# Four graph layers on one core: the end of layer 0 in another order, and layer 3's first products moved into the division of layer 2's sums

### What does this kernel compute?

```python
# layer 0: GCN with degree normalisation
h = x @ W;  out = relu(segment_sum(h[row] * dinv[row] * dinv[col], col) + b)
# layer 1: GraphConv, edge weights w
out = segment_sum(x[src] * w, dst) @ W_rel.T + b_rel + x @ W_root.T
# layer 2: attention, 4 heads of 64: softmax of leaky_relu(es[src] + ed[dst]) over each dst
out = segment_sum(alpha * z[src], dst)
# layer 3: edge weights w again
out = relu(segment_sum((x @ W3)[src] * w, dst) + b3)
```

### What was edited?

1. GpSimd clears `big1` after layer 1's second tile instead of after layer 0's last aggregate.
2. SyncE loads adjacency tiles 0 and 1 for layer 1 before it stores tile 24.
3. The blocks of layer 1's tile 0 (`first_dense`) are put between the transposes and `relate` of layer 0's last steps, in four portions; they use `out_banks[1]`, so layer 1's tiles swap banks.
4. In the loop of division, up to two blocks of layer 3's products are issued at each step from step 5 on, between `turn_sums` and `turn_x_next`. By the schedule's rule 23 blocks of tile 0 and 20 of tile 1 come in the loop, none of tile 2. Layer 3 rotates through three PSUM banks in place of two.

```diff
+        banks3 = [banks[4], banks[5], banks[2]]
+        blocks3, taken3 = {t: [] for t in range(NT + 3)}, [0] * len(banks3)
+        for step in range(NT + 3):
+            for j, begin in enumerate((5, 8, 12)):
+                while step >= begin and taken3[j] <= step - 5 and len(blocks3[step]) < PAIR:
+                    blocks3[step].append((j, taken3[j]))
+                    taken3[j] += 1
...
+            for t in range(NT - 1):
+                store_a(t)
+            sp.wait_ge(s_wz, 1)
+            sp.wait_ge(s_wTc, 2)
+            sp.wait_ge(b_h, NT)
+            sp.wait_ge(a_stored[0], 16)
+            load_a(slots1[0], 0, a1_loaded[0])
+            sp.wait_ge(a_stored[1], 16 * (NT // 2))
+            load_a(slots1[1], 1, a1_loaded[1])
+            store_a(NT - 1)
...
-            pool.wait_ge(c_dense, nswb * NT)
-            pool.sem_inc(held, 1)
+            pool.wait_ge(e1["dense"], 2)
             G.memset(big1[:, 0:2 * NPAD], 0.0)
             G.memset(big1[:, 2 * NPAD:], 0.0).then_inc(acc_clear, 1)
...
+            def first_dense(blocks):
+                for b in blocks:
+                    pe.wait_ge(e0["y"], b + 1)
+                    ins = mm(out_banks[1][:, 0:D], slots1[0][:, b, :], ybuf[:, b, :], start=(b == 0), stop=(b == NT - 1),
+                             skip_group_check=True)
+                return ins
...
+                if t == NT + 1:
+                    first_dense(range(4, 7))
                 if 2 <= t <= NT + 1:
                     turn_x_next(e0, t - 2, e0["xn"])
+                if t == NT:
+                    pe.wait_ge(a1_loaded[0], 16)
+                    pe.wait_ge(e0["u"], NT - 1)
+                    first_dense(range(0, 4))
+                elif t == NT + 1:
+                    first_dense(range(7, 10))
+            first_dense(range(10, NT)).then_inc(e1["dense"], 1)
...
-            pe.wait_ge(e0["res"], NT)
             pe.wait_ge(s_wz, 1)
             for t in range(NT + 2):
-                if t < NT:
-                    dense(t, out_banks[t % 2], slots1, a1_loaded, e0["y"], e1, e1["u"])
+                if 1 <= t < NT:
+                    dense(t, out_banks[(t + 1) % 2], slots1, a1_loaded, e0["y"], e1, e1["u"])
...
+                for j, b in blocks3[t]:
+                    if b == 0:
+                        pe.wait_ge(a3_loaded[j], 16)
+                    pe.wait_ge(e2["y3"], b + 1)
+                    mm(banks3[j][:, 0:D], slots3[j][:, b, :], ybuf[:, b, :], start=(b == 0), stop=False, skip_group_check=True)
                 if 2 <= t <= NT + 1:
                     turn_x_next(e2, t - 2, e2["xn"])
...
             for t in range(NT):
-                dense(t, out_banks[t % 2], slots3, a3_loaded, e2["y3"], e3, e3["u"])
+                dense(t, banks3[t % 3], slots3, a3_loaded, e2["y3"], e3, e3["u"], buffers=3, taken=taken3[t] if t < 3 else 0)
```

More of the change, by code:

```diff
@@ L336, in _, with load_a, store_a @@
             nswb = sp.value_load(nswb_i[0:1, 0:1], min_val=1, max_val=MOST)
-            for t in range(NT):
+            def load_a(slot, t, loaded):
+                sp.dma_start(slot.rearrange("p b d -> p (b d)"), atab[t]).then_inc(loaded, 16)
+            def store_a(t):
                 sp.wait_ge(c_wad, nswb * (QUADS * (t + 1)) + QUADS)
@@ L340, in _ @@
                 sp.dma_start(atab[t], aw[t % 2].rearrange("p b d -> p (b d)")).then_inc(a_stored[t % 2], 16)
-            def load_a(slot, t, loaded):
-                sp.dma_start(slot.rearrange("p b d -> p (b d)"), atab[t]).then_inc(loaded, 16)
-            for t in range(NT):
-                s = t % 4
[L347 to L353, removed]
+            for t in range(NT - 1):
[8 more added lines that the diff above has]
+            store_a(NT - 1)
+            for t in range(2, NT):
+                s = t % 4
+                if t == 2:
                     sp.wait_ge(c_oh, nswb * (2 * NT) + 2)
@@ L356, in _ @@
                 elif t == 3:
+                    sp.wait_ge(a_stored[0], 16 * (NT - NT // 2))
                     sp.wait_ge(s_srcs, 48)
@@ L897, in _ @@
                     dve.wait_ge(e1["dense"], k + 1)
-                    V.tensor_tensor(u2[:, k % 2, :], out_banks[k % 2][:, 0:D], x_sb[:, k, :], ALU.add).then_inc(e1["u"], 1)
+                    V.tensor_tensor(u2[:, k % 2, :], out_banks[(k + 1) % 2][:, 0:D], x_sb[:, k, :], ALU.add).then_inc(e1["u"], 1)
                     dve.wait_ge(e1["u"], k + 1)
@@ L1056, in _ @@
                 dve.wait_ge(e3["dense"], t + 1)
-                V.tensor_tensor(u, out_banks[t % 2][:, 0:D], bias[:, 2, :], ALU.add).then_inc(e3["u"], 1)
+                V.tensor_tensor(u, banks3[t % 3][:, 0:D], bias[:, 2, :], ALU.add).then_inc(e3["u"], 1)
                 dve.wait_ge(e3["u"], t + 1)
@@ L1220, in _, with dense @@
                     pe.wait_ge(c_dig, nswb * (2 * (t + 1)) + 2)
+                if t == NT + 1:
+                    first_dense(range(4, 7))
                 if 2 <= t <= NT + 1:
                     turn_x_next(e0, t - 2, e0["xn"])
-            def dense(t, bank, slots, loaded, yready, e, uready):
+                if t == NT:
[5 more added lines that the diff above has]
+            first_dense(range(10, NT)).then_inc(e1["dense"], 1)
+            def dense(t, bank, slots, loaded, yready, e, uready, buffers=2, taken=0):
                 s = t % 4
                 pe.wait_ge(loaded[s], 16 * (t // 4 + 1))
-                if t >= 2:
-                    pe.wait_ge(uready, t - 1)
-                for b in range(NT):
+                if t >= buffers:
+                    pe.wait_ge(uready, t - buffers + 1)
+                for b in range(taken, NT):
                     if t == 0:
                         pe.wait_ge(yready, b + 1)
-                    ins = mm(bank[:, 0:D], slots[s][:, b, :], ybuf[:, b, :], start=(b == 0), stop=(b == NT - 1))
+                    ins = mm(bank[:, 0:D], slots[s][:, b, :], ybuf[:, b, :], start=(b == 0), stop=(b == NT - 1),
+                             skip_group_check=True)
                 ins.then_inc(e["dense"], 1)
```

### What did one profiled run look like?

The page is one execution under the profiler, slowest core; times in us unless marked ns, Lnnn a source line. Parts: engine busy times, 40 slices in busy tenths (PEclk is TensorE's granted clock), DMA queues, the critical chain, the costliest instruction groups (busy, mean ns, idle before and its releaser), DMA issues.

```text
span 1777.1 us, 37754 instructions
## 1 busy us (share of the span) xinstructions
PE 1588.4 (89%) x13731; PEld 1296.0 (73%) x13731; DVE 1186.3 (67%) x2739; ACT 511.2 (29%) x996; POOL 514.9 (29%) x540
## 2 busy tenths in 40 slices
PE   5779999999998999999778888888888777999998
PEld 4568787878885888888646666666666556888887
DVE  9788999999998122222279999999999876121111
ACT  0432232323231000000245555555555454000000
POOL 0032121211113000000077777777777600000000
PEclk9989999999999999999869999998998979999999
DMA  8912212121215244443144444444444421444440
GB/s 215 57 41 82 112 79 115 79 115 79 115 79 227 78 141 143 159 159 130 49 111 112 113 112 114 111 114 111 113 112 113 97 112 38 160 165 170 172 169 14
DMA packets 81220, 203.71 MB, mean 115 GB/s; under 512 B 42635, under 2 KB 57327, under 8 KB 71439
## 3 DMA queue, kind: packets, MB, share of 16 engines
q1 hardware_dynamic: 60047, 141.94, 25.5%
q0 software_dynamic: 20992, 59.37, 12.7%
HBM read 153.00 MB, written 53.57 MB: 116 GB/s over the span
## 4 chain that ended last, share of the span: by engine, by line
PE 57%; POOL 15%; DVE 13%; issue 12%; ACT 1%; DMA 1%; DVEq 1%; POOLq 0%; SPq 0%; ACTq 0%
PE bank L1232 30%; POOL ring L469 15%; PE bank L1176 9%; PE bank L1168 5%; PE bank L1161 2%; PE bank L1194 2%; DVE work L801 2%; PE bank L1318 1%; PE bank L1240 1%; DVE big L814 1%; DMA ring<-attention_rows,work 1%; PE bank L1134 1%; ACT work L590 1%; PE bank L1185 1%; DVE stats L819 1%
## 5 line engine op out<-in xcount | busy, mean ns | idle before, releaser
L469 POOL DMA_INDIRECT ring<-attention_rows,work x420 | 398.7, 949 | 150.0 <-issue 147.3
L1232 PE MATMUL bank<-big,ring 128*128 128x256 f32 x1250 | 273.0, 379 | 0.9 <-DVE x_sb L839 0.9
L1232 PE MATMUL bank<-big 128*128 128x256 f32 x1250 | 272.9, 379 | 0.0
L1232 PEld LDWEIGHTS bank<-big,ring 128*128 128x128 f32 x1250 | 236.5, 190 | 33.4 <-DVE x_sb L839 1.7
L1232 PEld LDWEIGHTS bank<-big 128*128 128x128 f32 x1250 | 236.6, 190 | 31.7
L1318 PE MATMUL bank<-work,ring 128*65 128x48 f32 x3360 | 236.7, 231 | 9.7 <-ACT work L590 8.6
L1318 PEld LDWEIGHTS bank<-work,ring 128*65 128x65 f32 x3360 | 225.8, 146 | 18.2 <-ACT work L590 16.2
L1176 PE MATMUL bank<-big 128*128 128x256 bf16 x1875 | 209.0, 273 | 0.9
L1176 PEld LDWEIGHTS bank<-big 128*128 128x128 bf16 x1875 | 181.4, 98 | 25.3 <-ACT big L512 4.6
L590 ACT ACTIVATE work<-work 128x960 f32<-128x960 f32 x84 | 161.5, 1923 | 84.3 <-DVE work L988 84.3
L1057 DVE TENSOR_TENSOR u<-bank,bias 128x256 f32<-128x256 f32 x25 | 10.6, 425 | 211.4 <-PE bank L1232 211.4
(11 more groups left out here) (214 smaller groups left out, 1979.2 us busy)
## 6 DMA issues: line engine op xcount, KB each, us to landing
adjacency<-big SPq DMA_DIRECT2D x25, 1600.0 KB, 5.2
ring<-adjacency SPq DMA_DIRECT2D x25, 1600.0 KB, 6.9
big<-adjacency SPq DMA_DIRECT2D x25, 1600.0 KB, 7.3
ring<-attention_rows,work POOLq DMA_INDIRECT x420
edge_rows<-edge_list SPq DMA_DIRECT2D x1, 4983.0 KB
x_sb<-in_x SPq DMA_DIRECT2D x1, 3072.0 KB
out_x<-xnT SPq DMA_DIRECT2D x24, 128.0 KB, 4.4
work<-attention_rows SPq DMA_DIRECT2D x168, 1.1 KB
```

What stands on the lines that cost most here:

```text
L469: G.indirect_dma_start(out=rows[0:EP, s, c, 0:ZG], out_offset=None, in_=ztab[:, :], in_offset=bass.IndirectOffsetOnAxis(ap=idx[:, g, c:c + ...
L1232: ins = mm(bank[:, 0:D], slots[s][:, b, :], ybuf[:, b, :], start=(b == 0), stop=(b == NT - 1))
```

### What were the times without the change?

| what | before |
|---|---|
| median of 3 runs | 1779.27 us (1779.17 to 1781.78) |
| profiled execution, its own time | 1778.9 us |
| its span | 1777.1 us |
| mean granted TensorE clock | 0.962 of full |
| PE (TensorE matmul) busy | 1588.4 us, 89% |
| DVE (VectorE) busy | 1186.3 us, 67% |
| ACT (ScalarE) / POOL (GpSimd) busy | 511.2 / 514.9 us |
| chain that ended last, by engine | PE 57%, POOL 15%, DVE 13%, issue 12% |
| chain, `dense` (L1232) | 30% |
| `dense` matmuls | 2500 records, 545.9 us |

### Faster or slower?

Run time went down by 1.5%.

The changed kernel takes 1752.35 us (median of 4 runs, 1751.21 to 1753.45) against 1779.22 us for the kernel before in the same measurement. The ratio is 0.9846 with a 95% interval of 0.9829 to 0.9863, so 26.9 us less. The profiled execution took 1751.32 us.

A forecast was written before the change was run, and what follows sets the result against it. The prediction took PE to be full in layers 1 and 3, and VectorE to set the division's pace with PE near its limit. 1779.3 - 8.8 (end of layer 0) - 16 (division, net) = 1754.5 us, range 1748 to 1763 us.

The forecast's parts named there:

- the clearing stretches normalise, and TensorE waits for that: End of layer 0: normalise takes 4.42 and 3.43 us while GpSimd clears, 0.41 us afterwards; PE waits for it.
- both slow normalises count: End of layer 0: clearing later takes about 4.0 and 3.0 us off VectorE's chain.
- 8.8 us at the end of layer 0: Passage to layer 1: with later clearing and early blocks, layer 1's first tile ends 8.8 us sooner.
- 581.3 us: Predicted end of layer 1's first tile, instead of 590.15 us, counted from the end of relate at about 561.5 us.
- two blocks in a step of the division bring it to the limit of TensorE: Loop of division: PE comes to about 2.4 us a step, estimated 0.15 us more for each of 20 steps, 3 us.
- 18.8 - 3, rounded to 16: Division and layer 3: 43 blocks of 0.44 us, 18.8 us, leave layer 3; less 3 us of longer steps, net 16 us.
- 0.88 us of blocks in 0.82 us of idle time: Division step: two blocks set against PE's idle time, putting PE at about 2.4 us a step.
- the worst case: Division: TensorE's clock stays at half, 48 us more, about 1799 us; chance of slower by over 0.2% was 0.02.

### Why was the prediction right, and which terms were off?

The main cause of the 26.9 us: TensorE, full inside layers 1 and 3, was given their products in two places where it had waited, and one of these waits was itself made shorter. Moving 43 blocks of layer 3 into the loop of division alone made 1761.51 us out of 1778.96, 17.45 us. The other 9.2 us came at the end of layer 0: there a memset on GpSimd had held up the normalise that TensorE waited for, and moving this memset alone brought layer 1's second tile 6.56 us forward; early loads and early blocks did the rest. The forecast was 1754.5 us, about 2.1 us above what was measured: both mechanisms were right, and each of the two gains came out larger than stated.

- **Forecast: the clearing stretches normalise, and TensorE waits for that.** It held. With the clearing alone moved behind layer 1's second tile, normalise fell from 4.42 to 0.41 us and layer 1's second tile came 6.56 us sooner after the same `relate`. In the whole change with the clearing put back, the kernel took 1758.10 us, 5.75 us more. The forecast that both slow normalises count, the one of 4.42 us and the one of 3.43 us, held too. Where the clearing was put back it cost 6.35 us: 4.0 us of waiting for the first, 1.75 us from the next `relate` to the transpose that needs the second, and 0.6 us in the transpose and blocks behind, at half clock. The 1.75 us have two causes that lie over each other: the second normalise ended at 571.15 us, and a `relate` of 3.78 us in place of 1.98 ended together with it. Which of the two would have cost how much alone was not measured; normalise by itself would have held the transpose nearly as long. This `relate` followed 4.1 us in which TensorE was idle, and the granted clock was 0.50 from 567 to 572 us; in the changed kernel, with a wait of 1.66 us in place of 4.1, it was 1.00 from 560 to 580 us. The page "SBUF — State Buffer" of the Trainium skill, section "Who interferes with whom", says that GpSimd and VectorE share a port pair, that the forms of `tensor_scalar` that use both ports contend for it, and that the later one waits for the whole instruction of the earlier; the trace agrees: each of the five slow rows, 3.43 to 4.42 us long, in the kernel before, the changed one and the one with the clearing put back, ends 0.14 to 0.16 us after a memset that had begun before it.
- **Forecast: 8.8 us at the end of layer 0.** The mechanism held, the size was 1.0 us too small: 9.80 us from `relate` to the second tile, start to start, and 9.2 us by the medians. The term that was mis-sized was the sum of the rows' durations. A row's duration runs to the modelled end of its last matmul, and the next matmul starts before that: `relate`, 1.98 us long, was followed 1.82 us later (563.79 to 565.61), and the transpose of 0.38 us by a block after 0.22 us (565.61 to 565.83). Three `relate` of 2.0 us were counted and took 5.24 us from start to start, two transposes of 0.4 us took 0.44 us, and the 25 blocks 10.81 in place of 11.0 us. The terms as the forecast names them also add up to 581.5 us and not to its 581.3 us.
- **Forecast: two blocks in a step of the division bring it to the limit of TensorE, 0.15 us more in each of 20 steps, 3 us.** These 3 us did not come. The step stayed at 2.38 us and the loop grew by 0.59 us, so the gain was 18.28 - 0.59 = 17.7 us in the trace where 18.8 - 3, rounded to 16, were forecast. The 0.15 us came from no row; the forecast's own count, 0.88 us of blocks in 0.82 us of idle time, gives 0.06 us. And that count has the same mistake as above: from start to start `turn_sums` takes 0.25 us, two blocks 0.86 to 0.87, the transpose 0.27 and the product 0.87, 2.25 us of a step of 2.37, whereas durations and idle times gave 2.4. With three blocks in a step, tried in the changed kernel, this count gives 2.68 us, and 2.68 us were measured: 0.30 us more for a block of 0.43 us, so 0.13 us had been free. The page "Perfetto Trace Analysis" of the Trainium skill, section "Identifying the Most-Contended Engine", says that busy time of matmuls is a poor measure of TensorE's headroom and advises to judge it by the share of weight loads, beside the share of peak arithmetic. The trace agrees: in two windows of the changed loop PE reads 10.00 of 10 us busy and its weight loads 7.89 and 7.91, while about 0.12 us of each step were still free; with three blocks in a step, and nothing free, PE reads the same 10.00 and the weight loads 8.63 to 8.72.
- **Forecast of the worst case: TensorE's clock at half through the division, 48 us more.** It did not happen: the granted clock is 1.00 in the windows from 1446 to 1476 us of the changed kernel. Only the first steps ran below it, as before the change: 0.50 in the first 10 us of the changed loop and 0.62 in the next 4, against 0.61 in the first 10 us of the loop before.
- **Not taken apart.** The early loads of the tiles were not tried without the early blocks. The first block ran at 565.83 us right behind the transpose, without idle time, so tile 0 was in place; what a later load would have cost was not measured. An estimate from the trace of the kernel before: its load of tile 0 was issued at 559.88 us, and loads of this kind took 6.9 us to land (median of 25), which gives 566.8 us, so the blocks could have begun about 1 us later.

### What carries over to other kernels?

Where two engines alternate in a loop and one sets the pace, count the other's room from start to start of its rows, and fill it with work from a stage that this engine bounds: here each of 43 blocks of 0.44 us moved into the loop was worth about 0.41 us (17.45 us in all), with 2.25 us of work in a step of 2.37, and each of 19 further ones about 0.15 us by the traces, a gain that the measured times alone don't separate from their spread. A clearing on GpSimd is not free merely because GpSimd is idle: put it where no engine waits for VectorE's results. And before a slow row is charged to a slower clock, look whether another wait would have ended at the same time.

### What did the runs show of the hardware that was not expected?

- The half-clock spells of the loop before cost nothing, because VectorE set the pace: a step of 2.62 us (transposes at 1455.24 and 1457.86 us) was followed by one of 2.13 us (1459.99), 4.75 us for two, which is twice 2.375. In the changed loop, with PE full, the granted clock was 1.00 in every window from 1440 us on.

```profile
1455.24 0.69 PE L1185 MATMUL bank<-ident,x_sb 128*128 128x128 f32 x2 [0.83 <-DVE x_sb L825]
1455.72 1.91 PE L1376 MATMUL bank<-w_sb,xnT 128*128 128x256 f32 x4
...
1457.86 0.63 PE L1185 MATMUL bank<-ident,x_sb 128*128 128x128 f32 x2
...
1459.99 0.44 PE L1185 MATMUL bank<-ident,x_sb 128*128 128x128 f32 x2 [0.21 <-ACT big L614]
```

- The two gains at the end of layer 0 hardly overlap. The later clearing alone took 6.56 us from `relate` to layer 1's second tile, the early loads and blocks with the clearing left early took 3.45 us, 10.01 us together, and both in one kernel took 9.80 us.

- Only normalise was held up by the clearing. In the kernel before, other rows of VectorE that began beside the same memset kept their times: 0.47 us at 565.46 us and 0.43 us at 566.42 us, against 0.48 and 0.43 us for the same work with no memset beside it in the changed kernel.

```profile
565.33 5.57 POOL L452 MEMSET big<- 128x6400 f32 x1
565.46 0.47 DVE L831 SCALAR_TENSOR_TENSOR u<-bank,dinv,bias 128x256 f32<-128x256 f32 x1
...
566.42 0.43 DVE L819 BATCH_NORM_STATS2 stats<-u 128x6 f32<-128x256 f32 x1
```
